# Graph coordinates in partition bands, and the distances of four graphs from one matrix product

## What was changed

The weights of the coordinates are laid out in eight copies of three columns, so that one product in full precision gives 24 useful rows in a band of 32 partitions. Each of the four graphs has a band of its own; the result is 128x128 instead of 3x512. ScalarE makes two factors of it, VectorE multiplies them (full and rounded), and by vectors with one number for each partition it chooses in each row the high part, the low part, a plain number or -0.5. V has the rows of one graph in each block of columns and zeros elsewhere, so that one pass over 512 columns gives the distances of all four. The copies by DMA are gone. The coordinate product now stands ahead of conv1 and the two activations ahead of the splits of q and k. The vectors are made once, in the setup.

```diff
 ScalarE, after h1_hi (the old two activations stood after values(t)):
+                    groups(act, s_full, l)
+                    groups(act, coord_split, l - 1)
+                    nc.scalar.activation(coord[:, 0], ps_s3, ACT.Identity, bias=se_bias[:, :])
+                    nc.scalar.activation(coord[:, 1], ps_s3, ACT.Identity, bias=pick[:, 6:7], scale=pick[:, 4:5]
+                                         ).then_inc(coord_made, 1)
                 if not opening:
                     high_qk(0, p)
                     high_qk(1, p)
                     values(t)
-                if has(l):
-                    groups(act, s_full, l)
-                    groups(act, dist_full, l - 1)
-                    count(act, v_rows, 32 * l)
-                    for row, f in ((0, ACT.Identity), (32, ACT.Square)):
-                        last = nc.scalar.activation(U[row:row + 3, :, :].rearrange("p b n -> p (b n)"),
-                                                    ps_s3[row:row + 3, :], f, bias=se_bias[row:row + 3, :])
-                    last.then_inc(u_made, 1)
 VectorE, between the addition of msg_bias and add_edge(t, 2):
+                        groups(dve, coord_made, l)
+                        V_.tensor_tensor(coord_full[:, :], coord[:, 0], coord[:, 1], ALU.mult)
+                        V_.tensor_tensor(coord_hi[:, :], coord[:, 0], coord[:, 1], ALU.mult).then_inc(coord_split, 1)
+                        groups(dve, coord_split, l)
+                        V_.tensor_scalar(coord_u[:, :], coord_full[:, :], kind[:, 1:2], pick[:, 2:3], ALU.mult, ALU.add)
+                        V_.tensor_scalar(coord_v[:, :], coord_full[:, :], kind[:, 4:5], pick[:, 3:4], ALU.mult, ALU.add
+                                         ).then_inc(coord_picked, 1)
+                        groups(dve, coord_picked, l)
+                        groups(dve, dist_full, l - 1)
+                        V_.scalar_tensor_tensor(U[:, :], coord_hi[:, :].bitcast(F32), pick[:, 0:1], coord_u[:, :],
+                                                ALU.mult, ALU.add)
+                        for b in range(G):
+                            rows = slice(BAND * b, BAND * b + BAND)
+                            last = V_.scalar_tensor_tensor(V[rows, b], coord_hi[rows, :].bitcast(F32), pick[rows, 1:2],
+                                                           coord_v[rows, :], ALU.mult, ALU.add)
+                        last.then_inc(uv_made, 1)
                     add_edge(t, 2)
 TensorE:
                 if has(l):
+                    groups(pe, h2_made, l)
+                    groups(pe, adjT_made, l)
+                    for b in range(G):
+                        last = mm(ps_s3[BAND * b:BAND * b + BAND, :], w_full[:, W_S, 0:BAND],
+                                  h2[:, 1 - q, b * P:(b + 1) * P], start=True, stop=True)
+                    last.then_inc(s_full, 1)
+                if has(l):
                     groups(pe, h2_lo_made, l)
                     groups(pe, z_tanh_made, l - 1)
                     product(ps_conv1, [(W(W_C1), h2T)]).then_inc(conv1_full, 1)
-                    groups(pe, adjT_made, l)
-                    product(ps_s3, [(W(W_S), h2T)]).then_inc(s_full, 1)
...
                     groups(pe, odd_made, l)
-                    count(pe, v_rows, l * 32 + 32)
-                    for b in range(G):
-                        last = mm(ps_dist[:, b * P:(b + 1) * P], U[:, b], V[:, b], start=True, stop=True)
-                    last.then_inc(dist_full, 1)
+                    groups(pe, uv_made, l)
+                    mm(ps_dist, U[:, :], V[:, :, :].rearrange("p b n -> p (b n)"), start=True, stop=True
+                       ).then_inc(dist_full, 1)
 SyncE, in step:
-                if has(t - 1):
-
-                    groups(sp, u_made, t - 1)
-                    sp.dma_start(V[0:3, :, :], U[0:3, :, :]).then_inc(v_rows, 16)
-                    sp.dma_start(V[64:67, :, :], U[32:35, :, :]).then_inc(v_rows, 16)
```

More of the change, by code:

```diff
@@ L49 @@
 EVEN_TAPS, ODD_TAPS = TAPS // 2 + 1, TAPS // 2
-W_V, W_O, W_MSG = range(3)
-(W_C1, W_IR0, W_IR1, W_IZ0, W_IZ1, W_IN0, W_IN1, W_S, W_HR, W_HZ, W_HN, W_TAP) = range(12)
+W_V, W_O, W_MSG, W_S = range(4)
+(W_C1, W_IR0, W_IR1, W_IZ0, W_IZ1, W_IN0, W_IN1, W_HR, W_HZ, W_HN, W_TAP) = range(11)
+COORDS = 3
+COPIES = 8
+BAND = P // G
 W_PAIR = W_TAP + TAPS
@@ L82, in build @@
         w_lo = sb("w_lo", [P, BLOCKS, P], F32R)
-        w_full = sb("w_full", [P, 3, P])
+        w_full = sb("w_full", [P, 4, P])
         qk_hi = sb("qk_hi", [P, 2, HD, H], F32R)
@@ L144, in build @@
         odd_res = sb("odd_res", [P, G, HALF])
-        U = sb("U", [P, G, P])
-        V = sb("V", [P, G, P])
+        band = sb("band", [P, BAND])
+        copy = sb("copy", [P, COPIES])
+        kind = sb("kind", [P, 6])
+        pick = sb("pick", [P, 7])
+        coord = sb("coord", [P, 2, P])
+        coord_full = sb("coord_full", [P, P])
+        coord_hi = sb("coord_hi", [P, P], F32R)
+        coord_u = sb("coord_u", [P, P])
+        coord_v = sb("coord_v", [P, P])
+        U = sb("U", [P, P], F32R)
+        V = sb("V", [P, G, P], F32R)
         msg = sb("msg", [P, G, P])
@@ L187, in build @@
         ps_qk = bank[1], bank[0]
-        ps_adjT, ps_s3, ps_v = bank[4], bank[4], bank[5]
+        ps_adjT, ps_s3, ps_v = bank[4], bank[4][:, 0:P], bank[5]
         ps_r, ps_gin = bank[0], bank[1]
@@ L201, in build @@
         adj_in = [sem("adj_in0"), sem("adj_in1")]
-        xr_in, v_rows, out_st = sem("xr_in"), sem("v_rows"), [sem("out_st0"), sem("out_st1")]
+        xr_in, out_st = sem("xr_in"), [sem("out_st0"), sem("out_st1")]
         const_made, ident_made, zeros_made = sem("const_made"), sem("ident_made"), sem("zeros_made")
@@ L217, in build @@
         rden_widened = sem("rden_widened")
-        (h2_made, hT_made, h1_made, u_made, msg_made, near_made, v_made, exp_made,
+        (h2_made, hT_made, h1_made, coord_made, msg_made, near_made, v_made, exp_made,
          probT_made, n_hi_made, c_hi_made, ghn_made, aT_made, r_tanh_made, z_tanh_made,
          nn_made) = (sem(n + "_made") for n in (
-             "h2", "hT", "h1", "u", "msg", "near", "v", "exp", "probT", "n_hi", "c_hi",
+             "h2", "hT", "h1", "coord", "msg", "near", "v", "exp", "probT", "n_hi", "c_hi",
              "ghn", "aT", "r_tanh", "z_tanh", "nn"))
@@ L236, in build @@
         msg_added = sem("msg_added")
+        coord_split, coord_picked, uv_made, picks = (
+            sem(n) for n in ("coord_split", "coord_picked", "uv_made", "picks"))
         odd_added, odd_res_made = sem("odd_added"), sem("odd_res_made")
@@ L282, in run @@
                 step(t, t % 2)
-        block_src = {W_C1: c1_n, W_S: se_n, W_HR: hh_n[:, 0, :], W_HZ: hh_n[:, 1, :], W_HN: hh_n[:, 2, :]}
+        block_src = {W_C1: c1_n, W_HR: hh_n[:, 0, :], W_HZ: hh_n[:, 1, :], W_HN: hh_n[:, 2, :]}
         for gate, first in enumerate((W_IR0, W_IZ0, W_IN0)):
@@ L292, in build @@
             block_src[W_PAIR + k - 1] = c2_n[:, :, 2 * k]
-        batches = [range(b, min(b + 4, BLOCKS)) for b in range(0, BLOCKS, 4)]
-        LD_VEC = 14
+        batches = [range(b, min(b + 4, end)) for start, end in ((0, W_PAIR), (W_PAIR, BLOCKS))
+                   for b in range(start, end, 4)]
+        LD_VEC = 15
         SU = 4 + len(batches)
-        FIRST_PAIRS = 4 + W_PAIR // 4
+        FIRST_PAIRS = 4 + (W_PAIR + 3) // 4
         ps_setup = bank[6], bank[7]
@@ L311, in _ @@
                 sp.dma_start(n, w).then_inc(ld_w1, 16)
+            sp.wait_ge(zeros_made, 1)
+            sp.dma_start(se_n[0:COPIES * COORDS, :],
+                         w_se.unsqueeze(0).to_broadcast([COPIES, COORDS, P])).then_inc(ld_w1, 16)
             sp.dma_start(xt[:, 1], x_g[1]).then_inc(x_in[1], 16)
-            sp.wait_ge(zeros_made, 1)
             sp.dma_start(ih_n, w_ih.rearrange("(g o) c -> o g c", o=P)).then_inc(ld_w2, 16)
             sp.dma_start(hh_n, w_hh.rearrange("(g o) c -> o g c", o=P)).then_inc(ld_w2, 16)
-            for row in (0, 32, 64):
-                sp.dma_start(se_n[row:row + 3, :], w_se).then_inc(ld_w2, 16)
             sp.dma_start(c2_n, conv2_w).then_inc(ld_c2, 16)
@@ L323, in _ @@
                 sp.dma_start(vec_n[row:row + 3, :], v.rearrange("(g o) -> g o", o=P)).then_inc(ld_vec, 16)
-            for row in (0, 32, 64):
-                sp.dma_start(se_bias[row:row + 3, :], b_se.unsqueeze(1)).then_inc(ld_vec, 16)
+            for row in range(0, P, BAND):
+                sp.dma_start(se_bias[row:row + COPIES * COORDS, :],
+                             b_se.unsqueeze(0).to_broadcast([COPIES, COORDS]).unsqueeze(2)).then_inc(ld_vec, 16)
             sp.dma_start(msg_bias[:, :], b_msg.unsqueeze(0).to_broadcast([P, P])).then_inc(ld_vec, 16)
@@ L387, in _ @@
             gp.memset(v_pad[:, :, :, :, :].rearrange("p b k f d -> p (b k f d)"), 0.0)
-            gp.memset(U[:, :, :], 0.0)
-            gp.memset(V[:, :, :], 0.0)
+            gp.memset(V[:, :, :].bitcast(F32), 0.0)
```

(37 more changed lines are left out.)

## The program it belongs to

```python
s = x @ w_se.T + b_se                      # 3 coordinates of each node
sq = jnp.sum(s * s, axis=-1)
dist = sq[:, :, None] + sq[:, None, :] - 2.0 * jnp.einsum('bnd,bmd->bnm', s, s)
A = jnp.exp(-dist) * mask
msg = jax.nn.relu(x @ w_msg.T + b_msg)
x_nmp = jnp.einsum('bnm,bmd->bnd', A, msg)
```

## Baseline

| what | value |
| --- | --- |
| time, median of 3 runs (lowest to highest) | 637.11 us (636.43 to 639.14) |
| profiled execution: its own time, its span | 639.96 us, 638.2 us |
| granted TensorE clock, mean | 0.958 of full speed |
| TensorE busy (weight loads) | 575.8 us, 90% (509.2 us, 80%) |
| VectorE busy | 466.8 us, 73% |
| ScalarE busy | 478.9 us, 75% |
| GpSimd busy | 475.0 us, 74% |
| one pass of 128x512 on TensorE | 0.39 to 0.40 us |
| the two activations that write U | 1.36 us a step |
| the distances, 8 passes of 128x128 | 1.05 us a step |

### Profiler output for the unedited kernel

One profiled execution on the slowest core, in us unless ns is written; L12 is line 12 of the kernel. 1 busy time (PEld: TensorE's weight loads), 2 busy tenths in 40 slices (PEclk: granted clock), 3 DMA queues, 4 the chain that ended last, 5 costly groups with the idle time before them and its releaser, 6 DMA issues. The chain is left out here.

```text
span 638.2 us, 14923 instructions
## 1 busy us (share of the span) xinstructions
PE 575.8 (90%) x4922; PEld 509.2 (80%) x4922; DVE 466.8 (73%) x964; ACT 478.9 (75%) x1550; POOL 475.0 (74%) x342
## 2 busy tenths in 40 slices
PE   2572799999999999999999999999999999989883
PEld 1452688898989898888889898989888898979682
DVE  2581568887888888788878788887878887875522
ACT  2465386978889696969787897969697978869431
POOL 5948069797979798888969797978889697962233
PEclk9758589999999999999999999999999999999997
DMA  6929163553729182735446281917264453600000
GB/s 186 209 65 189 34 169 65 149 102 124 144 68 196 33 203 60 174 73 160 91 133 126 95 168 33 228 35 193 54 179 85 137 93 107 142 17 19 2 18 16
DMA packets 51532, 69.85 MB, mean 109 GB/s; under 512 B 4537, under 2 KB 38992, under 8 KB 47280
## 3 DMA queue, kind: packets, MB, share of 16 engines
q1 hardware_dynamic: 51504, 69.50, 44.8%
HBM read 48.32 MB, written 20.97 MB: 109 GB/s over the span
## 5 line engine op out<-in xcount | busy, mean ns | idle before, releaser
L533 ACT ACTIVATE prob<-prob,minus_max 128x128 f32<-128x128 f32 x512 | 198.2, 396 | 23.8 <-DVE minus_max L777 23.8
L412 POOL TENSOR_TENSOR prob<-prob,neg 128x1024 f32<-128x1024 f32 x64 | 158.0, 2468 | 5.0
L408 POOL TENSOR_TENSOR prob<-adj_t,we 128x1024 f32<-128x1024 f32 x64 | 124.1, 1940 | 22.4 <-PE ps_t L1058 17.7
L533 ACT ACTIVATION_READ_ACCUMULATOR prob<-prob,minus_max 128x1 f32 x512 | 100.0, 195 | 0.0
L1018 PE MATMUL ps<-h_hi,w_hi 128*128 128x256 f32 (+1 forms) x272 | 81.9, 301 | 6.0 <-POOL h_lo L422 6.0
L777 DVE TENSOR_REDUCE minus_max<-prob 128x8 f32<-128x1024 f32 x64 | 77.7, 1214 | 1.1
L735 DVE TENSOR_TENSOR prob<-ps_s,prob 128x1024 f32<-128x1024 f32 x48 | 57.8, 1203 | 27.8 <-PE ps_s L978 27.7
L1018 PE MATMUL ps<-h_hi,w_lo 128*128 128x256 f32 (+1 forms) x272 | 78.0, 287 | 0.0
L1018 PE MATMUL ps<-h_lo,w_hi 128*128 128x256 f32 (+1 forms) x272 | 77.9, 287 | 0.0
L1058 PE MATMUL ps_t<-ident,prob 128*128 128x128 f32 x512 | 69.0, 278 | 2.0 <-ACT probT L544 2.0
L544 ACT ACTIVATE probT<-ps_t 128x512 f32<-128x512 f32 x128 | 69.0, 596 | 0.1
(11 more groups left out here) (195 smaller groups left out, 1591.1 us busy)
## 6 DMA issues: line engine op xcount, KB each, us to landing
Q<-qk_dram SPq DMA_DIRECT2D x64, 256.0 KB, 4.7
qk_dram<-q_split SPq DMA_DIRECT2D x16, 512.0 KB, 2.8
qk_dram<-k_split SPq DMA_DIRECT2D x16, 512.0 KB, 3.5
K<-qk_dram SPq DMA_DIRECT2D x32, 256.0 KB, 7.0
K<-qk_dram SPq DMA_DIRECT2D x64, 128.0 KB, 7.8
xt<-in_x_dram SPq DMA_DIRECT2D x16, 256.0 KB, 3.5
adj_t<-in_adj_dram SPq DMA_DIRECT2D x16, 256.0 KB, 2.8
xr<-in_x_dram SPq DMA_DIRECT2D x16, 256.0 KB, 2.8
```

The costliest lines, as they stand in the source:

```text
L408: gp.tensor_tensor(prob[:, b], adj_t[:, parity, b].unsqueeze(1).broadcast_to([P, H, P]), we[:, :].unsqueeze(2).broadcast_to([P, H, P]), AL ...
L412: gp.tensor_tensor(prob[:, b], prob[:, b], neg[:, b].unsqueeze(1).broadcast_to([P, H, P]), ALU.add).then_inc(edge_made, 1)
L533: last = nc.scalar.activation(prob[:, b, h], prob[:, b, h], ACT.Exp, bias=minus_max[:, b, h:h + 1], accum_out=sums[:, b, h:h + 1])
```

## Measured

Change in run time: +15.9%.

The changed kernel takes 738.22 us (median of four; 736.77 to 739.75), against 636.77 us for the kernel before (median of four): a ratio of 1.1585, 95% interval 1.1546 to 1.1623. The profiled execution has a span of 735.9 us. That is 101 us more, 6.3 us for each of the 16 steps on average.

The account below looks back on a forecast made before the run. TensorE sets the pace, with ScalarE and VectorE delivering just in time. Counting 0.8 us more a step gives 13 us, less under 1 us for one setup batch fewer, plus 1 us new VectorE setup: 649 us, range 627 to 668.

Parts of the forecast that it names:

- the price of the nine operations: VectorE, ahead of the second edge addition: nine new operations at 0.28 us each, 2.5 us together, more where they meet GpSimd.
- where the excess goes: Behind the second edge addition's 1.73 us idle: about 1.4 us excess goes straight through row maximum to exponentials; slack 0.2 us.
- the overlap: Growth of each step: about 1.2 us by the sum, counted as 0.8 us because some will overlap.
- the activations ahead of the q and k splits: ScalarE: both new activations delay the splits, graph 1's row maximum and its exponentials by about 0.6 us a step.
- TensorE's saving: TensorE's distances: cheaper weight loads save about 0.6 us a step, about 10 us in all, but this turns into a wait.
- My strongest way to a faster kernel: Nine operations at half price fit VectorE's idle time, TensorE's 0.6 us remain each step: 628 us; chance of faster 0.26.
- the coordinate product, moved ahead: TensorE: three passes, about 0.7 us, shrink, but the projections' 0.38 us idle waiting for hT_lo grows; little is won.

## Looking back

### Why the prediction was wrong

I forecast 649 us with a range of 627 to 668 us; it took 738.22 us. The direction and the path were right, one duration was far too small. In the step, VectorE makes coordinates ready for TensorE by nine new operations; behind them it adds an edge term to the scores of the second of four graphs and takes their row maximum, and ScalarE's exponentials of that graph wait for this.

**The main cause.** VectorE's nine new operations take 8.28 us a step, where they take 2.87 us with GpSimd held back, since one of them that meets an operation of GpSimd's lasts until that operation ends; they stand ahead of an edge addition from which the row maximum, the exponentials and then TensorE follow without slack. The numbers: with the nine left out the kernel took 644.9 us; with a block of 2.6 us of operations that GpSimd does not hold up, at the same place, 661.9 us; with the nine themselves 738.2 us. With the nine left out and the two new activations of ScalarE put back behind the splits of q and k, it took 637.0 us. So about 76 us of the 101 are GpSimd's hold, about 17 us the block's own length, and about 8 us the place of the new activations on ScalarE (7 us by the ratios; the run without the nine has only two executions).

**The step that failed: the price of the nine operations.** I took 0.28 us for each, 2.5 us together, from a normalisation of 128x128 that ran while GpSimd was idle, and wrote "more where they meet GpSimd" without putting a number to it. They took 8.28 us. With GpSimd held back the nine took 2.87 us, so the price was nearly right for an idle GpSimd. But GpSimd was busy for 74% of the kernel and nearly without pause in just that stretch. The trace of the kernel before showed what that means, in the scaling of the even columns, on 128x256, and GpSimd's operation beside it:

```profile
308.62 2.02 DVE L758 SCALAR_TENSOR_TENSOR late<-late,scale,res 128x256 f32<-128x256 f32 x1
```

```profile
308.25 2.09 POOL L408 TENSOR_TENSOR prob<-adj_t,we 128x1024 f32<-128x1024 f32 x1
```

The first ended at 310.64, the second at 310.34. The shortest of the 16 scalings took 0.43 us, the median 2.01 us: such an operation cost 2 us where it met one of GpSimd's. An estimate by that row, made with the outcome known: five of the nine held up by the operations that GpSimd had there (0.7 to 2.4 us each) come to about 8 us. The Trainium skill, SBUF — State Buffer, in "SBUF: two separate sides", calls the pair of ports that the two engines share an "exclusive lock", "not a bandwidth split". By that rule the forecast would have been a wait until GpSimd's operation ends, and the traces agree: the operation that writes U took 2.07 us and ended 0.15 us behind GpSimd's, where it takes 0.35 us alone.

**Right: where the excess goes.** I said that what exceeds the 1.73 us of idle time before the edge addition goes straight through the row maximum to the exponentials of graph 2, and that TensorE gets its results just in time, with 0.2 us of slack. In the changed kernel ScalarE waits 6.39 us there. The same sum with the measured length, 8.28 + 0.6 - 1.73 - 0.2, gives 6.95 us a step, and an inner step grew by 6.9 us (34.9 to 41.8 us).

**Wrong besides: the overlap.** I took the 1.2 us that the sum gave with my price and counted 0.8 us, as some would overlap; no row stood behind that. With the block of 2.6 us that GpSimd does not hold up, an inner step took 36.1 us, 1.2 us more than before, and the kernel lost 24 us (637.57 to 661.88 us) where I had counted 13. (The terms of my forecast also add up to 650 us, not 649.)

**Right in kind, a little too large: the activations ahead of the q and k splits.** I priced 0.6 us a step; putting them back, with the nine left out, gave 7.9 us, 0.5 us a step. With the nine in place, putting them back gave nothing (738.6 us): VectorE came to them earlier and waited longer for the same GpSimd operation.

**Right: TensorE's saving is lost.** I expected a saving of 0.6 us a step that turns into a wait. With the nine out and the activations back, TensorE's busy time fell by 12.9 us in 480 us and the kernel took 637.0 us, as before (ratio 0.9994, 0.9968 to 1.0019). My strongest way to a faster kernel, 628 us, therefore did not exist: even with no new work on VectorE the saving did not show. I had also said that the coordinate product, moved ahead, would win little because the wait behind it grows. It did: TensorE's weight loads waited 16.9 us for VectorE's hT_lo there, 8.3 us in the kernel before. That VectorE and ScalarE set the pace through the row maximum is read from the timelines; no run isolates it.

**Not the cause: TensorE's own wait for U and V.** It is 3.91 us in a step and 50.6 us in the kernel, the most visible new wait of TensorE. From the edge addition to VectorE's operation hT_lo in the next step it is 27.22 us in the changed kernel, and 27.22 us with the block of 2.6 us, where TensorE does not wait there. So the wait runs beside the path and adds nothing. It even shelters VectorE: with TensorE's wait taken away the kernel took 809.9 us, as TensorE released GpSimd's next operations sooner, and the four operations that write V took 7.21 instead of 3.56 us.

**Clock.** In the changed kernel the granted clock is 0.91 on average, against 0.958 in the profile of the kernel before. It falls to 0.50, the lower of its two levels (1.2 GHz), for 2.5 us behind TensorE's wait of 3.91 us and is back at 1.00 some 5 us on. With the block of 2.6 us it stays at 1.00 there, and the two stretches of 27.22 us are alike: the fall costs the step nothing.

### What to carry to other kernels

Price a new VectorE operation by the GpSimd operation that will run beside it, not by its own length: where it reads two tensors from SBUF, or is a tensor_scalar from SBUF to SBUF like coord_u here, it can last until GpSimd's current operation ends, and a chain of small ones can pay that again and again. Statistics, row maxima and additions with one operand in PSUM kept their length beside GpSimd here. And before counting a saving on the busiest engine, look at whether its inputs arrive with any slack: in the kernel before, TensorE was busy for 98.6% of the inner stretch (473.15 of 480 us), and work taken from it still bought nothing.

### What the runs showed of the hardware

- Operations of VectorE back to back do not keep the shared path from GpSimd. With GpSimd running without a pause beside them, the median of the operations that write V was 1.89 us (unhindered 0.34 us): GpSimd's next operation got in between two of them.
- U started by the trace at 375.20 and GpSimd's edge product at 375.22, and it was U that took 2.07 us, the product keeping its 1.90 us. Recorded starts this close do not tell who holds the path.
- The four operations on 32 partitions cost 0.34 us each unhindered (1.41 us together), and U on all 128 partitions costs 0.35 us: splitting one 128-partition operation into four bands made it four times as dear.
- One removed wait on TensorE made the kernel 72 us slower (738.22 to 809.9 us): GpSimd was released sooner, and the stretch from the addition of msg_bias to the second edge addition, which holds the nine operations, grew from 8.8 to 12.4 us. The rest of the step grew by 2.4 us too (27.2 to 29.6 us).
